# A recurrent layer with tokens on partitions by chunk, and its output written step by step

**Trace summary.** One profiled execution on the slowest core, in us unless ns is written; L12 is line 12 of the kernel. 1 busy time (PEld: TensorE's weight loads), 2 busy tenths in 40 slices (PEclk: granted clock), 3 DMA queues, 4 the chain that ended last, 5 costly groups with the idle time before them and its releaser, 6 DMA issues. The chain is left out here.

```text
span 3814.6 us, 82427 instructions
## 1 busy us (share of the span) xinstructions
PE 3109.2 (82%) x29120; PEld 2152.8 (56%) x29152; DVE 2983.3 (78%) x5876; ACT 2603.2 (68%) x5243; POOL 2413.3 (63%) x2896
## 2 busy tenths in 40 slices
PE   7999589999999999999997577688848966678486
PEld 3766356666666666666665354366636634466455
DVE  3999579999999999999999476389957764278754
ACT  4887489999999999999996320167646554177562
POOL 2899578888999888888984330168755330044850
PEclk7999799999999999999999777777758977889698
DMA  3000100000000000000000522500000012600424
GB/s 94 21 27 26 51 5 13 24 24 24 24 20 17 24 24 24 24 24 24 24 18 19 125 68 94 204 29 24 13 6 1 1 25 86 248 5 1 126 53 127
DMA packets 271007, 172.54 MB, mean 45 GB/s; under 512 B 41648, under 2 KB 249976, under 8 KB 268536
## 3 DMA queue, kind: packets, MB, share of 16 engines
q1 hardware_dynamic: 270600, 167.25, 15.2%
HBM read 116.59 MB, written 50.60 MB: 44 GB/s over the span
## 5 line engine op out<-in xcount | busy, mean ns | idle before, releaser
L1246 DVE TENSOR_TENSOR_SCAN mam_hs<-mam_dA,mam_ps_b 128x1024 f32<-128x1024 f32 x512 | 1141.5, 2270 | 80.7 <-issue 43.8
L1162 ACT ACTIVATE mam_dA<-mam_dt,mam_A 128x496 f32<-128x496 f32 x1024 | 658.7, 710 | 0.4
L1018 PE MATMUL mam_ps_h<-mam_ident,mam_hs 128*128 128x128 f32 x4096 | 549.6, 277 | 60.6 <-ACT mam_hTb L1170 30.1
L1018 PEld LDWEIGHTS mam_ps_h<-mam_ident,mam_hs 128*128 128x128 f32 x4096 | 454.2, 142 | 226.2 <-issue 148.5
L1170 ACT COPY mam_hTb<-mam_ps_h 128x512 f32<-128x512 f32 x768 | 423.9, 588 | 96.6 <-PE mam_ps_h L1018 96.6
L1004 PE MATMUL mam_ps_b<-mam_DB,mam_dtxt 32*128 32x512 f32 x2048 | 292.5, 638 | 77.7 <-DVE mam_hs L1246 73.6
L1031 PEld LDWEIGHTS mam_ps_y<-mam_hTb,mam_WC 128*32 128x32 f32 x8192 | 208.9, 109 | 133.2 <-issue 124.4
L1031 PE MATMUL mam_ps_y<-mam_hTb,mam_WC 128*32 128x128 f32 x8192 | 276.7, 276 | 0.3 <-issue 0.3
L780 POOL TENSOR_TENSOR mam_cv<-mam_cv,mam_tap 128x512 f32<-128x512 f32 x180 | 239.1, 1328 | 14.1
L816 POOL TENSOR_TENSOR mam_WC<-mam_cp,mam_m 128x128 f32<-128x128 f32 x512 | 194.4, 410 | 19.9 <-POOL mam_cv L780 14.8
L1256 DVE COPY mam_hTb<-mam_ps_h 128x512 f32<-128x512 f32 x256 | 174.3, 681 | 37.8 <-PE mam_ps_h L1018 35.9
(11 more groups left out here) (742 smaller groups left out, 8225.6 us busy)
## 6 DMA issues: line engine op xcount, KB each, us to landing
moe_wg<-in_L_ffn_weight SPq DMA_DIRECT2D x32, 1024.0 KB, 14.2
rnn_xr<-x SPq DMA_DIRECT2D x23, 512.0 KB, 6.2
l1y_wh<-mode_weights SPq DMA_DIRECT2D x16, 544.0 KB, 3.7
gat_hg<-in_x SPq DMA_DIRECT2D x16, 512.0 KB, 7.0
h<-gat_out SPq DMA_DIRECT2D x32, 256.0 KB, 2.3
mam_ht<-h SPq DMA_DIRECT2D x128, 64.0 KB, 2.0
mam_hr<-h SPq DMA_DIRECT2D x128, 64.0 KB, 2.0
mam_xt<-in_x SPq DMA_DIRECT2D x128, 64.0 KB, 2.1
```

Source lines behind the costliest of these rows:

```text
L1018: last = pe.transpose(ps_h[n][:, q * P:(q + 1) * P], hs[:, w % 3, c:c + P], ident[:, :])
L1162: act.activation(dA[:, h, :, n, 1:], dt[:, i % 2, h, :].rearrange("p (q t) -> p q t", q=Q)[:, :, 1:], ACT.Exp, scale=A[:, h, n:n + 1]).the ...
L1246: dve.tensor_tensor_scan(hs[:, w % 3, :], dA[:, h, first:first + 2, :, :].rearrange("p q s t -> p (q s t)"), ps_b[:, 2 * (w % 2):2 * (w % ...
```

**Starting point.**

| what | value |
|---|---|
| median of three runs | 3824.55 us (3813.07 to 3825.85) |
| profiled execution, its own time | 3816.29 us |
| its span in the profile | 3814.6 us |
| busy PE / DVE / ACT / POOL over the span | 82% / 78% / 68% / 63% |
| first load of the last layer | 3609.53 us |
| first matmul of the recurrence | 3685.22 us |
| last copy of a state into `y` | 3763.61 us |
| first transpose of the last block | 3770.70 us |

**Reference program.**

```python
def _ln_t(v, eps=1e-5):
    m = jnp.mean(v, axis=-1, keepdims=True)
    s = jnp.var(v, axis=-1, keepdims=True)
    return (v - m) / jnp.sqrt(s + eps)

def _L3_ffn_ref(x, W, V, gamma, beta):
    B, T, H = (x.shape[0], x.shape[1], W.shape[0])
    Wx = jnp.einsum('bti,hi->bth', x, W)
    flat = Wx.reshape(B * T, H)
    mean = jnp.mean(flat, axis=0)
    var = jnp.var(flat, axis=0)
    Wx = ((flat - mean) * jax.lax.rsqrt(var + BN_EPS) * gamma + beta).reshape(B, T, H)
    def step(yt, wx_t):
        yt = jax.nn.sigmoid(wx_t + yt @ V.T)
        return (yt, yt)
    _, ys = jax.lax.scan(step, jnp.zeros((B, H)), jnp.swapaxes(Wx, 0, 1))
    return jnp.swapaxes(ys, 0, 1)

t = t + _L3_ffn_ref(_ln_t(t), L3_ffn_W, L3_ffn_V, L3_ffn_gamma, L3_ffn_beta)
```

**Change tried.** A unit is now 8 of the 32 places in the chunks of one sequence: partition k holds chunk k, and a load brings 4 KB in one piece per partition. All of x5 stays on the chip (`xr`). The statistics of W u come from a Gram product: `u` gets a column of ones, and each row block adds u^T [u, 1] in one PSUM bank. In the recurrence each kept state is turned back by four transposes right after the step that reads it, added to `xr` in place by VectorE, and every four steps are stored (the last four in two halves). The last block remains only for the repeated recurrence, inside the branch.

```diff
-        xr = s.sb("xr", [P, KEEP, R2, C])
+        xr = s.sb("xr", [P, B, S, C])
+        xk = x5.rearrange("b t w c -> b (t w) c").rearrange("b (k s) c -> b k s c", s=S)
+        ok = y_out.rearrange("b t w c -> b (t w) c").rearrange("b (k s) c -> k b s c", s=S)
+            u = s2.sb("u", [P, 2, R2, C + 1])
+            ps_o = [banks[4], banks[6], banks[7]]
+            STORES = [(m, m + R) for m in range(0, S - R, R)] + [(S - R, S - R // 2), (S - R // 2, S)]
...
             def _(sp):
                 for w in range(UNITS):
-                    if w >= KEEP:
-                        sp.wait_ge(ua_ready, w - KEEP + 1)
-                        sp.wait_ge(ub_ready, w - KEEP + 1)
-                    sp.dma_start(xr[:, w % KEEP, :, :], xv[w]).then_inc(xin[w % KEEP], 16)
+                    b, first = place(w)
+                    sp.dma_start(xr[:, b, first:first + R2, :], xk[b][:, first:first + R2, :]).then_inc(xin[w], 16)
...
+                for first, end in STORES:
+                    sp.wait_ge(added, end)
+                    sp.dma_start(ok[:, :, first:end, :], xr[:, :, first:end, :]).then_inc(stored, 16)
+                sp.wait_ge(stored, 16 * len(STORES))
...
             def _(pe):
-                def inputs(j):
-                    pe.wait_ge(uT_ready, j + 1)
-                    if j >= 2:
-                        pe.wait_ge(x_read, j - 1)
-                    pe.matmul(ps_x[j % 2][:, :].rearrange("p (s q) -> p s q", s=S), wT[:, :], uT[:, :, columns(j)],
-                              start=True, stop=True).then_inc(x_done, 1)
+                def products(w):
+                    for i in range(R2):
+                        last = pe.matmul(ps_g[:, 0:C + 1], u[:, w % 2, i, 0:C], u[:, w % 2, i, :],
+                                         start=(w == 0 and i == 0), stop=(w == UNITS - 1 and i == R2 - 1))
+                    last.then_inc(grammed, 1)
+
+                for w in range(UNITS):
+                    turn_rows(2 * w)
+                    turn_rows(2 * w + 1)
+                    products(w)
+                pe.wait_ge(w_ready, 1)
+                pe.wait_ge(gram_ready, 1)
+                pe.matmul(ps_m[:, C:C + 4], wT[:, :], mean_u[:, :], start=True, stop=True)
+                pe.matmul(ps_m[:, 0:C], gram[:, :], wT[:, :], start=True, stop=True).then_inc(mixed, 1)
+                pe.wait_ge(spread_ready, 1)
+                pe.matmul(ps_m[:, C + 4:C + 8], spread[:, :], ones[:, :], start=True, stop=True).then_inc(moments_done, 1)
...
+                def outputs(t):
+                    m = t - WARM - 1
+                    if m >= NO:
+                        pe.wait_ge(added, m - NO + 1)
+                    for b in range(B):
+                        pe.wait_ge(y_ready[b // BG], t)
+                        last = pe.transpose(ps_o[m % NO][:, b * C:(b + 1) * C], ys[:, t % RING, b * CH:(b + 1) * CH],
+                                            ident[:, :])
+                    last.then_inc(out_turned, 1)
 
                 for t in range(STEPS):
                     for g in range(G):
...
                         pe.matmul(z, vT[:, :], state(t, g), start=False, stop=True).then_inc(z_ready[g], 1)
+                    if t > WARM:
+                        outputs(t)
+                outputs(STEPS)
...
             def _(dve):
-                dve.wait_ge(x_read, 2 * UNITS)
-                step(dve.bn_aggr(mv[:, :], sx[:, :, :].rearrange("p n k -> p (n k)")))
-                step(TS(vx[:, :], mv[:, 1:2], eps, None, ALU.add))
+                dve.wait_ge(grammed, UNITS)
+                step.mark(TS(gram[:, :], ps_g[:, 0:C], 1.0 / (B * L), None, ALU.mult))
+                step.mark(TS(mean_u[:, :], ps_g[:, C:C + 1].broadcast_to([P, 4]), 1.0 / (B * L), None, ALU.mult))
+                step.join()
+                dve.sem_inc(gram_ready, 1)
+                dve.wait_ge(mixed, 1)
+                dve.wait_ge(w_ready, 1)
+                TT(spread[:, :], ps_m[:, 0:C], wT[:, :], ALU.mult).then_inc(spread_ready, 1)
+                dve.wait_ge(moments_done, 1)
...
-                for t in range(WARM + 1, STEPS + 1):
-                    for g in range(G):
-                        dve.wait_ge(y_ready[g], t)
-                        dve.tensor_copy(y[:, group(g), t - WARM - 1], state(t, g)).then_inc(kept[g], 1)
+                for m in range(S):
+                    dve.wait_ge(out_turned, m + 1)
+                    v = xr[:, :, m, :]
+                    TT(v, v, ps_o[m % NO][:, :].rearrange("p (b c) -> p b c", b=B), ALU.add).then_inc(added, 1)
...
         with nc.If(again > 0):
             with nc.Fori(0, CH - 1):
                 run_again()
-
-        with ExitStack() as c2:
-            s2 = Scope(nc, c2, tag + "o")
...
+            write_again()
```

More of the change, by code:

```diff
@@ L4104, in recurrent_network @@
     NG = N // G
+    BG = B // G
     WARM = 12
+    STEPS = WARM + S
     TOL = 2.0 ** -19
@@ L4108, in recurrent_network @@
     R2 = 2 * R
+    BLOCKS = S // R2
     HALVES = W // S
     UNITS = BT // R2
-    KEEP = 9
     ACTS = 5
@@ L4115, in recurrent_network @@
         s = Scope(nc, ctx, tag)
-        uT, y, y0 = s.sb("uT", [P, S, N]), s.sb("y", [P, N, S]), s.sb("y0", [P, N])
-        xr = s.sb("xr", [P, KEEP, R2, C])
+        uT, y0 = s.sb("uT", [P, S, N]), s.sb("y0", [P, N])
+        xr = s.sb("xr", [P, B, S, C])
+        y = xr[:, :, :, :].rearrange("p b s c -> p (b s c)").rearrange("p (n s) -> p n s", s=S)
         ident, wT, wn, wnT, vT = (s.sb(n, [P, C]) for n in ("ident", "wT", "wn", "wnT", "vT"))
@@ L4122, in recurrent_network, with measure @@
         ends, diff = s.sb("ends", [P, B, CH]), s.sb("diff", [P, N])
-        def measure(dve, step):
+        def measure(dve, step, last):
             first = y0[:, :].rearrange("p (b k) -> p b k", b=B)
             d = diff[:, :].rearrange("p (b k) -> p b k", b=B)
-            step(dve.tensor_copy(ends[:, :, :], y[:, :, S - 1].rearrange("p (b k) -> p b k", b=B)))
+            step(dve.tensor_copy(ends[:, :, :], last.rearrange("p (b k) -> p b k", b=B)))
             step(dve.memset(diff[:, :], 0.0))
@@ L4182, in _, with write_again @@
                     dve.wait_ge(kept, (S + 1) * G)
[L4183 to L4187, removed]
+                    measure(dve, step, y[:, :, S - 1])
+        def write_again():
+            xv = x5.rearrange("b t w c -> (b t) w c").rearrange("(n r) w c -> n w r c", r=R2)
+            ov = y_out.rearrange("b t w c -> (b t) w c").rearrange("(n h r) w c -> n h w r c", h=2, r=R)
+            with ExitStack() as c3:
+                s3 = Scope(nc, c3, tag + "o")
+                xo = s3.sb("xo", [P, RING, R2, C])
+                turned, added = s3.sem("turned"), s3.sem("added")
+                xin, stored = ([s3.sem(f"{n}{j}") for j in range(RING)] for n in ("xin", "stored"))
+                block = c3.enter_context(nc.Block())
+                @block.sync
+                def _(sp):
+                    for w in range(UNITS + 1):
+                        if w < UNITS:
+                            if w >= RING:
+                                sp.wait_ge(stored[w % RING], 32 * (w // RING))
+                            sp.dma_start(xo[:, w % RING, :, :], xv[w]).then_inc(xin[w % RING], 16)
+                        if w >= 1:
+                            for h in range(2):
+                                sp.wait_ge(added, 2 * (w - 1) + h + 1)
+                                sp.dma_start(ov[w - 1, h], xo[:, (w - 1) % RING, h * R:h * R + R, :]
+                                             ).then_inc(stored[(w - 1) % RING], 16)
+                    for j in range(RING):
+                        sp.wait_ge(stored[j], 32 * (UNITS // RING))
+                @block.tensor
+                def _(pe):
+                    for j in range(2 * UNITS):
+                        if j >= 8:
+                            pe.wait_ge(added, j - 7)
+                        for r in range(R):
+                            n = (j * R + r) * HALVES
+                            last = pe.transpose(banks[j % 8][:, r * C:(r + 1) * C],
+                                                y[:, n:n + HALVES, :].rearrange("p q s -> p (q s)"), ident[:, :])
+                        last.then_inc(turned, 1)
+                @block.vector
+                def _(dve):
+                    for j in range(2 * UNITS):
+                        w, h = divmod(j, 2)
+                        dve.wait_ge(xin[w % RING], 16 * (w // RING + 1))
+                        dve.wait_ge(turned, j + 1)
+                        v = xo[:, w % RING, h * R:h * R + R, :]
+                        dve.tensor_tensor(v, v, banks[j % 8][:, :].rearrange("p (r c) -> p r c", r=R), ALU.add
+                                          ).then_inc(added, 1)
@@ L4189, in recurrent_network @@
+        xk = x5.rearrange("b t w c -> b (t w) c").rearrange("b (k s) c -> b k s c", s=S)
+        ok = y_out.rearrange("b t w c -> b (t w) c").rearrange("b (k s) c -> k b s c", s=S)
         with ExitStack() as c2:
```

(125 more changed lines are left out.)

**Effect.** The edit saved 0.95% of the run time.

The changed kernel takes 3784.82 us (median, 3784.29 to 3796.33) against 3821.26 us of the kernel before (four executions; the 3824.55 us from which the forecast starts are the median of the first three): a ratio of 0.9905, 95% interval 0.9886 to 0.9923. The profiled execution took 3785.27 us, with a span of 3783.7 us; the profiled one of before had 3814.6 us, so 30.9 us lie between the two traces. The layers in front are the same code in every kernel here, yet the first load of the last layer came anywhere from 3609.5 to 3624.0 us in the traces of this study.

A forecast was written before the change was run, and what follows sets the result against it. The last block was taken to wait for transfers, the recurrence to be full on TensorE. Removing 43.9 us, less 16 us for transposes and 0.9 us at the end, gives 27 us less: 3824.55 to 3797 us, range 3783 to 3812 us.

The forecast's parts named there:

- the largest term of the sum: After the recurrence in the last layer: the stage that turns states back, adds and stores disappears, 43.9 us less.
- The size of the transposes: In the recurrence: four transposes per step in 32 steps are not hidden, adding 13.4 to 19.2 us, taken as 16 us.
- The end: Behind the last step: one turn and one add replace a copy of 0.42 us, 0.9 us more.
- The front: Ahead of the recurrence: GpSimd holds the normalising loop's pace, so nothing counted; larger load pieces may give 1 or 2 us.
- The way to slower: In the recurrence: turned steps lose the overlap of the halves, 47.6 us against 43.9 us, ending at 3828 us; chance 0.04.

**Why the prediction was right, and what it put in the wrong place.**

The prediction was 3797 us, 27 us less, in a range of 3783 to 3812 us; measured were 3784.82 us. That is inside the range by 1.8 us, and it owes this in part to chance, as the last paragraph of this section shows.

**The main cause.** Before the change, 43.9 us at the end were spent on turning the states back, adding x5 and storing, with seven sixteenths of x5 loaded again; TensorE was busy for 9.18 of 20 us there, and the transfers moved 314 GB/s. That block is gone, and only 14.0 us came back in the recurrence (92.4 against 78.4 us). With 1.9 us less ahead of the recurrence and 0.4 us more around the check the layer is 31.4 us shorter (173.6 against 205.1 us). The forecast's 27 us for the same stretch are 4.4 us less: 2 us in the transposes (16 against 14), 0.5 us at the end (0.9 against 0.4) and 1.9 us at the front (nothing counted).

**What removed the block: less work where it stands, and hiding.** The prediction reasoned as if the same work moved under the recurrence. With the turns, adds and stores put back behind the recurrence, and all else as after the change, the layer took 183.2 us: 21.8 of the 31.4 us remain although nothing is under the recurrence (2 us of them stand ahead of it). Taken apart further, with x5 loaded again the layer took 9.6 us longer than without (197.8 against 188.1 us), the check ahead of the adds instead of behind them 4.1 us (201.9 us; 3.1 of them behind the recurrence), and pieces of 512 bytes instead of 2 KB 4.9 us (188.1 against 183.2 us). Hiding is worth the last 9.6 us: it takes 22.4 us from the end (29.9 against 7.5 us) and pays 13 to 14 us for the transposes on a TensorE that was already full (92.4 us against 78.4 to 79.6 us without them). These shares hold for this order. With stores of 512 bytes, hiding takes the layer from 188.1 to 174.0 us, 14.1 us, and the larger pieces add 0.4 us behind it. So the largest term of the sum was right, since the 43.9 us were the whole block, and the adds and the stores were hidden as forecast; but this step alone explains 9.6 to 14.1 of the 31.4 us. The second loading and the check ahead of the adds, which the prediction did not price, make up the larger part of the rest. Whether the second loading could have been hidden as well was not tried.

**The size of the transposes.** Taken at 0.42 to 0.60 us for four, 16 us in all; the trace shows 0.44 us (a step of 2.17 against 1.72 us), 14 us in all. The rows draw four transposes as 0.60 us, but in a stream the next matmul starts 0.44 us after the first of them. The weight loads' 0.42 us were the better estimate.

**The end.** One turn and one add more behind the last step were put at 0.9 us; from the last sigmoid to the flag of the check it went from 4.3 to 4.6 us. The last store ran beside the check, as forecast.

**The front.** Nothing was counted for the Gram product on TensorE, which replaces the statistics of the products with W on VectorE, since GpSimd holds the pace of the normalising loop. The pace stayed (3.65 against 3.66 us a unit). But with the old statistics put back into the changed kernel the first matmul came 3.6 us later after the first load: 2.0 us in a single wait of GpSimd, for a VectorE that had itself waited 2.50 and 1.79 us for the first two matmuls by W, and 1.2 us in the chain ahead of the recurrence. Against the kernel before 1.9 us were gained; the forecast had allowed 1 or 2 us for the loads.

**The way to slower.** The kernel would have lost if each turned step had also waited for half a step: 0.60 + 0.86 = 1.46 us more a step. It did not: a step became 0.45 us longer, and TensorE is busy for 20.00 of 20 us with the transposes in.

**What stays open.** The medians lie 36.4 us apart and the layer accounts for 31.4 us. The rest lies within the interval of the ratio (0.9886 to 0.9923, 29 to 44 us) and within what the unchanged layers do by themselves: the first load of the last layer came between 3609.5 and 3624.0 us in eight traces. The traces show where: they agree within 4.6 us up to 2100 us (the last scan of one layer starts at 2097.8 to 2102.4 us) and lie 12.6 us apart soon after 3100 us (the first scaling of another at 3101.1 to 3113.7 us). Why, no run tells. These 5.0 us, and the 3.3 us by which the first median of the kernel before lay above the later one, carried the measured time to the edge of the range; by the 4.4 us of the layer alone it would stand at about 3793 us, well inside. The kernel with the work put back behind the recurrence shows the same from the other side: its whole time is 18.4 us above that of the changed kernel, its layer 9.6 us.

**What to carry to other kernels.**

When a serial last stage is moved under a stage that is full on one engine, count two things apart: what the stage would cost if it were merely done well where it stands (data kept instead of loaded again, large pieces, the check beside the stores), and what moving it then gains, less the work that lands on the full engine. Here that was 21.8 us without moving and 9.6 us for moving. The two are not independent: a size of pieces that costs 4.9 us in an exposed stage costs 0.4 us or nothing in a hidden one (174.0 against 173.6 us), so with small pieces moving was worth 14.1 us. Where the layers around a change vary by more than the change, measure it from its own first instruction.

**What the runs showed of the hardware.**

Stores in pieces of 512 bytes moved at about 287 GB/s, in pieces of 2 KB at 376 GB/s, both from the same tile with the transfer engines full. The Trainium skill (DMA: Bandwidth & Descriptors, section Specifications) puts the smallest transfer for line rate at 512 bytes; these runs do not agree, as pieces of exactly 512 bytes moved at a rate a quarter below that of 2 KB.

With the turns put behind the recurrence TensorE did nothing but transposes from 3780 to 3790 us and kept a granted clock of 1.00, the level of 2.4 GHz, after a full recurrence. The Trainium skill (TensorE: Matmul & The Clock Gate, Part 4: PE-mode transpose) says that the full clock does not engage for transposes; here they did not lose it. They also brought it up by themselves. In the last block of the kernel before TensorE does nothing but transposes, from 3770.70 us on, after an idle stretch:

```profile
3770.70:3778.60 7.90, 7.89 (x58) 7.90 (x59) 6.41 (x11) 0.00 (x0) 0.00 (x0) 0.80 0.66 186
```

Within that stretch the granted clock was 0.50 until 3772 us (the level of 1.2 GHz, as in the idle stretch ahead of it) and 1.00 from 3774 to 3784 us, with transposes alone in between. The 0.69 of 3780 to 3800 us is the mean over the pauses for loads that follow.
